# Head attention: the copy of a unit's accumulated output, on ScalarE or on VectorE

**Profiler page.** The page is one execution under the profiler, slowest core; times in us unless marked ns, Lnnn a source line. Parts: engine busy times, 40 slices in busy tenths (PEclk is TensorE's granted clock), DMA queues, the critical chain, the costliest instruction groups (busy, mean ns, idle before and its releaser), DMA issues. The chain is left out here.

```text
span 2573.2 us, 44204 instructions
## 1 busy us (share of the span) xinstructions
PE 2466.7 (96%) x17038; PEld 1221.6 (47%) x17038; DVE 1765.0 (69%) x2997; ACT 1732.6 (67%) x3068; POOL 318.3 (12%) x498
## 2 busy tenths in 40 slices
PE   5999999999999999999999999999999999999986
PEld 2444444444444444444444444555565555556565
DVE  5888888888988888888889613344344444444465
ACT  1788888888888888888888834556555555454543
POOL 0100100101101001001000000111111111111121
PEclk6999999999999999999999999999999999999988
DMA  6221211302202212112111110000000000000000
GB/s 171 80 69 42 89 39 33 105 22 50 89 23 49 89 48 79 50 33 93 36 25 24 31 28 26 13 13 13 13 13 21 13 21 13 21 1 9 1 9 25
DMA packets 54289, 104.35 MB, mean 41 GB/s; under 512 B 8208, under 2 KB 29872, under 8 KB 51888
## 3 DMA queue, kind: packets, MB, share of 16 engines
q1 hardware_dynamic: 54080, 101.52, 13.8%
HBM read 56.90 MB, written 43.55 MB: 39 GB/s over the span
## 5 line engine op out<-in xcount | busy, mean ns | idle before, releaser
L413 ACT ACTIVATE prob<-pair 128x512 f32<-128x512 f32 x2048 | 1111.3, 595 | 230.0 <-PE pair L485 192.5
L323 DVE TENSOR_REDUCE blk_max<-pair 128x2 f32<-128x1024 f32 x512 | 626.1, 1223 | 167.8 <-PE pair L475 151.4
L498 PE MATMUL pair<-prob,v_pad 128*32 128x256 f32 x8192 | 655.0, 391 | 6.7 <-ACT prob L413 0.6
L326 DVE TENSOR_REDUCE blk_max<-pair 128x16 f32<-128x1024 f32 x512 | 621.5, 1214 | 0.0
L475 PE MATMUL pair<-k_stack,q_stack 34*128 34x512 f32 x2048 | 518.4, 463 | 24.1 <-DMA q_stack<-z_scr 12.7
L485 PE MATMUL pair<-q_stack,k_stack 34*128 34x512 f32 x2048 | 530.0, 453 | 0.2
L485 PEld LDWEIGHTS pair<-q_stack,k_stack 34*128 34x128 f32 x2048 | 239.8, 184 | 262.0 <-ACT prob L413 214.2
L475 PEld LDWEIGHTS pair<-k_stack,q_stack 34*128 34x128 f32 x2048 | 208.2, 186 | 256.6 <-issue 174.3
L498 PEld LDWEIGHTS pair<-prob,v_pad 128*32 128x32 f32 x8192 | 161.3, 108 | 302.6 <-issue 161.5
L1366 ACT ACTIVATE hid<-pair,w_g 128x512 f32<-128x512 f32 x128 | 88.0, 688 | 275.3 <-PE pair L1536 274.1
L1536 PE MATMUL pair<-gated,w_h 128*128 128x512 f32 x512 | 230.2, 594 | 0.0
(11 more groups left out here) (189 smaller groups left out, 2377.8 us busy)
## 6 DMA issues: line engine op xcount, KB each, us to landing
q_stack<-q_scr SPq DMA_DIRECT2D x64, 256.0 KB
k_stack<-k_scr SPq DMA_DIRECT2D x64, 256.0 KB
q_scr<-X SPq DMA_DIRECT2D x7, 2048.0 KB, 6.8
k_scr<-X SPq DMA_DIRECT2D x14, 1024.0 KB, 10.6
X<-in_xT SPq DMA_DIRECT2D x8, 512.0 KB, 4.8
o_scr<-oT SPq DMA_DIRECT2D x256, 16.0 KB
inv<-r_scr SPq DMA_DIRECT2D x16, 256.0 KB, 3.3
o_in<-o_scr SPq DMA_DIRECT2D x16, 256.0 KB, 3.8
```

What stands on the lines that cost most here:

```text
L323: dve.tensor_reduce(blk_max[:, u % 2, heads, q, 0], max_ps[half][:, :].rearrange("p (e k) -> p e k", e=2), AX_X, ALU.max).then_inc(max_tak ...
L326: dve.tensor_reduce(blk_max[:, u % 2, heads, q, 1:NBLK], max_ps[half][:, :].rearrange("p (e n k) -> p e n k", e=2, k=KBLK), AX_X, ALU.max) ...
L413: act.activation(prob[:, tile % 2, h, :], ring[bank_of(("s", tile * G + h))][:, :], ACT.Exp, scale=SCALE0).then_inc(exp_done, 1)
L498: mm = pe.matmul(acc[32 * h:32 * h + 32, cols], v_pad[g % 2][:, tile, h, :], prob[:, tile % 2, h, cols], start=(tile == 0 and half == 0), ...
```

**Old kernel.**

| | before |
|---|---|
| time, median of 3 runs | 2575.02 us (2574.21 to 2576.12) |
| profiled execution, its time | 2574.96 us |
| its span | 2573.2 us |
| PE (TensorE matmul) busy | 2466.7 us, 96% |
| DVE (VectorE) busy | 1765.0 us, 69% |
| ACT (ScalarE) busy | 1732.6 us, 67% |
| POOL (GpSimd) busy | 318.3 us, 12% |
| copies of `acc`, first and last start | 87.3 and 1488.8 us |

**Reference program.**

```python
def body(carry, kv):                      # one block of 64 keys
    out, m, l = carry
    K_blk, V_blk = kv
    scores = jnp.einsum('bhqd,bhkd->bhqk', Q, K_blk) * SCALE
    m_new = jnp.maximum(m, scores.max(axis=-1, keepdims=True))
    corr = jnp.exp(m - m_new)
    exp_scores = jnp.exp(scores - m_new)
    chunk_sum = exp_scores.sum(axis=-1, keepdims=True)
    l_new = chunk_sum * corr + chunk_sum
    out_new = out * corr + jnp.einsum('bhqk,bhkd->bhqd', exp_scores, V_blk)
    return ((out_new, m_new, l_new), None)
...
return out / l
x = _layernorm(x + attention(x, ...))     # then MLP, causal attention, experts
```

**Modification.** The function that copies `acc` to `oT` moves from VectorE's program to ScalarE's, with the same three waits and the same semaphore. VectorE issued it behind its second reduction of the unit, ScalarE issues it behind the fourth exponential of tile 0. The copy of the last unit stands at the end of ScalarE's loop.

```diff
         @block.vector
-            def copy_acc(unit):
-                dve.wait_ge(pv_done, unit * NT + NT)
-                wait(dve, o_kept, unit * (G * 16))
-                wait(dve, sums_kept, unit * 16)
-                dve.tensor_copy(oT[:, :], acc[:, :]).then_inc(acc_copied, 1)
...
-                        if i == 1 and not (first and u == 0):
-                            copy_acc(unit - 1)
...
             each_batch(dve, batch)
-            copy_acc(B * UNITS - 1)
         @block.scalar
+            def copy_acc(unit):
+                act.wait_ge(pv_done, unit * NT + NT)
+                wait(act, o_kept, unit * (G * 16))
+                wait(act, sums_kept, unit * 16)
+                act.activation(oT[:, :], acc[:, :], ACT.Copy).then_inc(acc_copied, 1)
...
+                        if tile == 0 and not (first and u == 0):
+                            copy_acc(unit - 1)
                         if tile == 4 and not (last and u == UNITS - 1):
                             copy_max(unit + 1, u + 1)
...
             each_batch(act, batch)
+            copy_acc(B * UNITS - 1)
             mlp.copy_x1T(act, 0)
```

**Effect.** The kernel needs nearly the same time, 0.31% more.

| | before | after |
|---|---|---|
| time, median of 8 runs | 2575.17 us (2571.10 to 2576.39) | 2583.54 us (2581.01 to 2585.47) |
| ratio after / before, 95% interval | | 1.0031 (1.0022 to 1.0041) |
| profiled execution, its time | 2574.96 us | 2585.47 us |
| its span | 2573.2 us | 2583.7 us |
| its mean granted TensorE clock | 0.984 | 0.980 |

The kernel is slower by 8.4 us in the medians. The 10.5 us between the two profiled spans lie within the head attention: the first copy starts 0.4 us later, the last one 10.2 us later, and what follows differs by 0.3 us.

What follows compares the result with a forecast made beforehand. It took TensorE, nearly always occupied and issuing in order, as the bound in the head attention. 63 copies at 0.18 us add 11 us, VectorE's relief is credited with 1 us: 2585 us expected, range 2572 to 2594.

Steps and rivals of the forecast that it cites:

- The direction and the path: Head attention, unit start: later copy holds the first value product, nothing later returns it; slightly slower, chance 0.62 of over 0.2%.
- VectorE's relief: VectorE loses 0.68 us of work per unit in the head attention; credited with 1 us in all.
- The strongest rival: Weight-load idle before maximum scores, 36.5 us, truly holds TensorE; losing half gives about 2568 us; faster by over 0.2%: 0.13.
- The step: At each unit's start the moved copy ends about 0.19 us later; 63 copies at 0.18 make 11 us.
- the start of the moved copy: On ScalarE at a unit's start: taken as 735.86, the fourth exponential's end, so the copy ends about 736.46.
- The second route: Tile 2's second score: ScalarE's copy and four exponentials end at 738.72 against about 738.51, the same 0.2 us.

**Why the prediction was right, and where its sum was off.**

**The main cause: the copy of the accumulator ends later, and TensorE waits for it at each unit's start.** In both kernels the first value product of a unit starts 0.05 to 0.06 us behind the end of the copy. Before, TensorE stood idle 0.09 us there; with the copy on ScalarE the copy ends 0.07 to 0.08 us later, counted from the exponentials ahead of it, and TensorE stands idle 0.17. Its whole idle time before the value products grows from 6.6 to 11.2 us. The ends of the copies put the cost at 4.99 us for 61 unit starts and 0.28 for the last. Two runs show that it is this end and not ScalarE's added work. With VectorE still copying, but in two instructions that end 0.07 us later, the unit starts cost 4.25 us and the kernel took 2582.26 us against 2576.05. With an extra copy of 0.63 us on ScalarE, for which nobody waits, TensorE's idle time before the value products stayed at 6.6 us and the unit starts cost 1.1 us.

**The direction and the path were right.** The prediction read that the first value product would be held by the later copy, that nothing later in the unit would give the time back, and that VectorE's relief was worth next to nothing. A whole unit grew by 0.08 us in the median, as much as the step at its start, so the rest of it returned nothing. VectorE has 0.68 us less to do in a unit and spends it waiting: at the next maximum it now sits idle 0.37 us until TensorE's scores are there. The prediction judged that relief by a row that it misread: it took 738.45 for the end of VectorE's next maximum, which starts there. The reduction that ends just before TensorE goes on is the one ahead of it, at 737.32 + 1.22 = 738.54, 0.04 us before the next maximum scores' weights load at 738.58. After the change it ends 0.50 us before them (739.87 + 1.21 = 741.08 against 741.58), and TensorE still goes on only when ScalarE's exponentials release the score ahead of them. So the judgement holds. The strongest rival, that VectorE's second reduction truly held TensorE and that freeing it would make the kernel faster (2568 us), falls: the weight-load idle time that it ends is 37.5 us after and 36.5 before, and the matmuls themselves waited 3.2 us for it in both.

**The step was taken for twice its size.** The sum put 0.18 to 0.19 us on each boundary, 11 us in all; 0.08 and about 5.3 us were measured. The term that was mis-sized is the start of the moved copy: it was set at the end of the fourth exponential. But in the trace ScalarE starts the copy before the exponential ahead of it has ended: the copy starts at 738.68, while the four exponentials last until 736.54 + 2.25 = 738.79. That overlap of 0.11 us is the difference. The Trainium skill, in "ScalarE: Activation LUTs", section "What ACT_TABLE_LOAD costs", says that activations one behind the other overlap by about 93 ns; this trace comes near it, with 0.11 us. VectorE's copy had such an overlap as well, 0.09 us with the reduction ahead of it (734.46 + 1.22 = 735.68 against 735.59), but the prediction had that one in its sum, since it took that copy's start from the trace.

**The second route was not a route.** The prediction also let ScalarE's five instructions in a row, the copy and four exponentials, make the last exponentials of tile 1 late by 0.2 us. The same overlap, at both ends of the copy, takes that away: with the extra copy on ScalarE the exponentials ran in one piece and ended at 736.27 + 2.25 = 738.52, against about 738.51 before. With the copy moved, ScalarE even stood idle 0.18 us before the second pair of them and waited for TensorE. The second score of tile 2 came 2.24 us behind the value weights before, with the extra copy and with the moved one.

**A term was missing, and it filled the sum up; that the total came out was luck.** About 3 us of the 8.4 (8.4 less 5.3) are not at the boundaries. In the profiled execution after, TensorE's granted clock fell to 0.50 in the last unit, which took 4.5 us longer. The mean clocks of the other runs point the same way, though they do not say where the clock fell: the eight runs of the kernel after have 0.980 to 0.982, the 29 of the kernel before 0.982 to 0.984. With every copy on ScalarE except the one in the last unit, a profiled execution kept 0.984 and took 2579.46 us, with 4.24 us at the boundaries and none in the last unit; other runs of the same kernel with 0.980 and 0.981 took 2584.4 to 2585.1. What brings the clock down more often stays open. It is not the moved copy of the last unit alone: moved by itself it left the kernel at 2576.55 us (ratio 1.0003, 0.9994 to 1.0011), with the clock at 1.00 through that unit. And it needs no copy on ScalarE: with VectorE's copy in two halves the seven runs had 0.980 to 0.982, and with the extra copy the 11 runs had 0.981 to 0.983. The forecast of 2585 us came so near 2583.5 because a term twice too large stood in for one that it lacked. The boundaries alone, 5.3 us or 0.21%, would have lain at the edge of what the prediction called slower.

**What to carry to other kernels.**

When work moves between engines, compare when its result comes out, not how long it takes: the copy became shorter (0.60 instead of 0.68 us) and the kernel slower, since ScalarE came to it later. It stood in line on either engine, but behind the fourth exponential it started 2.14 us after the first one's start (738.68 - 736.54), behind VectorE's second reduction 1.99 us (735.59 - 733.60). Look for the engine that arrives at the result with no slack; here 0.07 to 0.08 us were paid at some 60 unit starts. A relief on an engine whose next result is not what the bottleneck waits for was worth nothing here, and an extra instruction of 0.63 us on an engine with gaps, for which nobody waits, cost 1.1 us at all unit starts together (the kernel took 2578.61 us against 2576.05, with a lower clock in the last unit).

**What the runs showed that was not expected.**

TensorE's mean clock differed between executions of one kernel (0.980 to 0.984 with all copies but one moved), and the profiled executions show falls at the end of the attention, in different places. In the last unit there are no maximum scores to make, and VectorE and TensorE have gaps. There the granted clock stood at 1.00 in the profiled executions of the kernel before and of the two in which the last unit's copy was treated apart from the others; it was 0.50 to 0.57 in that of the kernel after from about 1485 to 1500 us, and 0.59 from 1482 to 1485 with the extra copy. Behind the last unit it fell in the kernel before as well (0.69 in 1490 to 1495), and with VectorE's copy in two halves as late as 1500 to 1510 (0.81), where what follows the last copy took 3.0 us longer. So a fall is there in the kernel before too, and what differs is where it comes and how long it lasts. TensorE's busy time just before does not tell the executions apart: 5.51 us busy in a stretch of 6 came shortly before the fall in the kernel after, and was followed by a clock of 1.00 with one copy moved. In the kernel with all copies but one moved, runs lay 7 us apart (2577.86 to 2585.07), with the highest mean clock in the fastest and the lowest in the slowest, where the whole effect at the boundaries is 4 to 5 us. A single run of it could have been read either way.
